# A six-layer local-attention stack on eight cores: the next layer's Wqkv asked for later, behind Wo, W1, W2 and the scores of the middle pass

### Which function is being tuned?

```python
def attn_layer(x, Wqkv, qs, ksc, Wo):
    q, k, v = jnp.split(x @ Wqkv, 3, -1)          # 128 x 3072, 16 heads of 64
    q, k = l2norm(q) * qs, l2norm(k) * ksc
    q, k = rotary(q), rotary(k)                   # with a scale by position
    return local_attention(q, k, v) @ Wo          # windows of 32, each sees itself and the one before

for i in range(6):
    x = attn_layer(shift_tokens(x), Wqkv[i], q_scale[i], k_scale[i], Wo[i]) + x
    x = ffn_layer(shift_tokens(x), ln_g[i], ln_b[i], W1[i], b1[i], W2[i], b2[i]) + x
```

### What was edited?

The three loads of Wqkv for layer L+1 are issued behind those of layer L's Wo, columns, W1 and W2, and they wait in addition for the scores of layer L's middle pass. Number, size and targets of the transfers stay as they are, as does all work on the other engines.

```diff
             def load_qkv(layer):
                 if layer >= 2:
                     sp.wait_ge(fill_mm.sem, max(fill_mm.after((layer - 2, g)) for g in range(3) if (layer - 2, g) in FILLED))
+                    wait(sp, s_mm, (layer - 1, MIDDLE))
...
             load_ffn(0)
             load_qkv(1)
             for layer in range(1, DEPTH):
+                load_out(layer)
+                load_ffn(layer)
                 if layer + 1 < DEPTH:
                     load_qkv(layer + 1)
-                load_out(layer)
-                load_ffn(layer)
```

### What does the profiler show before the change?

The page is one execution under the profiler, slowest core; times in us unless marked ns, Lnnn a source line. Parts: engine busy times, 40 slices in busy tenths (PEclk is TensorE's granted clock), DMA queues, the critical chain, the costliest instruction groups (busy, mean ns, idle before and its releaser), DMA issues.

```text
span 301.1 us, 11255 instructions; the slowest of 8 cores (291.8 to 301.1 us)
## 1 busy us (share of the span) xinstructions
PE 240.9 (80%) x4880; PEld 151.0 (50%) x4880; DVE 205.1 (68%) x416; ACT 182.1 (60%) x352; POOL 135.0 (45%) x114
## 2 busy tenths in 40 slices
PE   6758986986896985787979787796976988877895
PEld 2535442444873461653646545365353665535663
DVE  1497627987559659758788584965858767578624
ACT  1545435775476577576875864766567675683364
POOL 4330474997107803917619381391542708172000
PEclk9985579999588799999999999998799997996699
DMA  5994000000500112005220602206022000310000
GB/s 148 342 337 166 2 1 0 3 4 3 211 2 2 35 41 74 2 13 202 74 75 4 211 2 74 75 2 213 2 72 76 2 4 2 111 38 2 4 2 13
DMA packets 7184, 19.95 MB, mean 66 GB/s; under 512 B 1696, under 2 KB 2784, under 8 KB 7008
## 3 DMA queue, kind: packets, MB, share of 16 engines
q1 hardware_dynamic: 6848, 19.07, 19.5%
q10 hardware_dynamic: 288, 0.17, 0.2%
HBM read 19.14 MB, written 0.10 MB: 64 GB/s over the span
## 4 chain that ended last, share of the span: by engine, by line
PE 52%; DVE 18%; ACT 11%; issue 10%; POOL 5%; DMA 2%; POOLq 1%; DVEq 0%; ACTq 0%
PE ps L733 12%; PE ps L801 6%; PE ps L750 6%; PE ps L823 5%; PE ps L859 5%; PE ps L774 4%; ACT qkT L1034 3%; DVE xmax L1143 3%; POOL by_cos L562 3%; PE ps L667 2%; POOL by_sin L571 2%; DVE raw L1303 2%; DVE row_sum L1289 2%; DMA in_a<-pack_a 2%; PE ps L766 2%
## 5 line engine op out<-in xcount | busy, mean ns | idle before, releaser
L562 POOL TENSOR_TENSOR by_cos<-raw,rot_cos 128x512 f32<-128x512 f32 x41 | 51.9, 1279 | 105.7 <-ACT raw L995 105.7
L733 PE MATMUL ps<-w_qkv,xs 128*32 128x512 f32 (+1 forms) x656 | 66.8, 519 | 13.8 <-DVE xs L1347 6.8
L571 POOL TENSOR_TENSOR by_sin<-by_sin,by_cos 128x512 f32<-128x512 f32 x41 | 51.8, 1277 | 5.9 <-DVE by_sin L1259 4.1
L995 ACT COPY raw<-ps 128x512 f32<-128x512 f32 x41 | 23.9, 584 | 22.6 <-PE ps L733 22.5
L733 PEld LDWEIGHTS ps<-w_qkv,xs 128*32 128x32 f32 x656 | 17.7, 111 | 37.7 <-issue 22.0
L1259 DVE TENSOR_TENSOR by_sin<-ps,rot_sin 128x512 f32<-128x512 f32 x41 | 27.5, 679 | 10.0 <-ACT raw L995 9.8
L1034 ACT COPY qkT<-ps 128x512 f32<-128x512 f32 x41 | 23.4, 586 | 17.2 <-PE ps L750 17.0
L1268 DVE SCALAR_TENSOR_TENSOR by_sin<-ps,by_sin 128x512 f32<-128x512 f32 x41 | 26.7, 686 | 7.2 <-ACT ps L1024 5.2
L750 PE MATMUL ps<-in_a,by_sin 128*128 128x128 f32 x164 | 26.8, 298 | 5.9 <-DVE by_sin L1268 4.3
L801 PEld LDWEIGHTS ps<-raw,v_row 32*64 32x64 f32 x1664 | 20.5, 147 | 17.3 <-DVE raw L1303 15.9
L801 PE MATMUL ps<-raw,v_row 32*64 32x64 f32 (+1 forms) x1664 | 22.2, 248 | 8.6 <-DVE raw L1303 7.7
(11 more groups left out here) (125 smaller groups left out, 386.7 us busy)
## 6 DMA issues: line engine op xcount, KB each, us to landing
w_qkv<-Wqkv SPq DMA_DIRECT2D x18, 512.0 KB, 6.0
w_o<-Wo SPq DMA_DIRECT2D x6, 512.0 KB, 3.3
in_c<-pack_c SPq DMA_DIRECT2D x1, 2048.0 KB, 13.7
w<-W SPq DMA_DIRECT2D x6, 341.0 KB, 3.0
w<-W SPq DMA_DIRECT2D x6, 192.0 KB, 3.2
in_w<-pack_w SPq DMA_DIRECT2D x1, 384.0 KB, 8.0
in_a<-pack_a SPq DMA_DIRECT2D x1, 320.0 KB, 5.7
in_w<-pack_w SPq DMA_DIRECT2D x1, 256.0 KB, 7.3
```

The lines of the kernel that those rows point to most:

```text
L562: nc.gpsimd.tensor_tensor(by_cos[:, slot].rearrange("p (k h d) -> p k h d", k=2, d=HDIM), raw[:, slot].rearrange("p (k h d) -> p k h d", k ...
L571: nc.gpsimd.tensor_tensor(by_sin[:, slot], by_sin[:, slot], by_cos[:, slot], ALU.add).then_inc(rot_done.sem, 1)
L733: mm = nc.tensor.matmul(ps[WIN * q:WIN * q + WIN, FILL[n % 2], width * i:width * i + width], xs[:, WIN * slot:WIN * slot + WIN], weights[: ...
```

### How long did it take before?

| | before |
|---|---|
| time, median of 3 runs | 303.06 us (302.92 to 303.22) |
| time of the profiled execution | 302.93 us |
| its span (core 3, the slowest) | 301.1 us |
| spans of cores 0 to 7 | 292.5, 297.7, 293.3, 301.1, 291.8, 292.8, 296.7, 298.7 us |
| TensorE busy | 240.9 us (80%), 4880 matmuls |
| VectorE, ScalarE, GpSimd busy | 205.1, 182.1, 135.0 us |
| DMA, mean over the span | 66 GB/s |
| chain that ended last, by engine | PE 52%, DVE 18%, ACT 11%, issue 10%, POOL 5%, DMA 2% |
| SyncE issues Wqkv of layers 3, 4, 5 at (core 3) | 134.27, 164.76, 202.66 us |
| SyncE issues W2 of layers 1 to 4 at (core 3) | 114.20, 154.05, 190.11, 228.70 us |
| granted TensorE clock of core 3, 195 to 202 us | 1.00 |
| the same, 208 to 216 us | 0.57 |

### What was predicted before the run?

Bound by a dependent chain through TensorE, VectorE and ScalarE, not weight transfers. Core 3 saves 1.37 + 1.77 us, 301.1 to 298.0; core 7 at 298.7 is then slowest, gain 2.4, so 303.06 becomes 300.7 us, range 297.8 to 304.5.

### Did it help?

Run time went up by 1.2%.

The change makes the kernel slower: the ratio of the times is 1.0123, with a 95% interval of 1.0091 to 1.0155. Over 20 runs each, the median is 306.76 us (302.92 to 312.07) after and 301.76 us (299.5 to 309.71) before. The slowest core is a different one from run to run, and it scatters by several us. A steadier number is the mean of the eight cores' spans, averaged over runs: 295.8 us before (13 runs, 294.5 to 296.6), 299.7 us after (11 runs, 298.5 to 300.6), 3.9 us more. Runs in which one die was over 1% longer at a lower granted clock, or which took over 1.5% more than the fastest of their kernel, are left out of these means and of all ratios, and the profiled execution of after is one of them.

What follows compares the result with a forecast made beforehand.

Steps and rivals of the forecast that it cites:

- bound by its chain and not by weights: Whole kernel: a dependent chain through TensorE, VectorE and ScalarE sets the time; no matmul of the layers waits for a DMA.
- no fill would wait for late weights: Fills of the layers: each moved burst still lands many microseconds ahead of its first fill, so no new wait.
- hold up TensorE's instruction supply: Core 3's scores behind layer 5's burst: TensorE stops 2.31 us for no semaphore, taken for instruction supply held up.
- the burst of layer 5 would be issued 12 us earlier: Core 3: issued at 202.66 us before, it would follow W2 of layer 3 at 190.11, about 12 us earlier.
- the stop of 2.31 us in core 3's scores: Scores right behind layer 5's burst: the stop falls to core 7's 0.94 us, a gain of 1.37 us.
- 1.77 us of clock: Core 3, 16 fill matmuls after the stop: 3.69 us at the lower clock return to 1.92, a gain of 1.77 us.
- the slowest core's gain is the kernel's: Core 3 goes from 301.1 to 298.0 us; core 7 at 298.7 is then slowest and sets the kernel's gain.
- its 2.4 us: Forecast gain of the whole kernel: 301.1 - 298.7 = about 2.4 us, taking 303.06 to 300.7 us.
- the other side: Values stage and fills: the stop reappears and a core loses its clock, 1.37 + 1.77 us more, 306.2 us; slower 0.23.

### Why was the prediction wrong?

The main cause of the outcome: the moved loads of Wqkv, 1.5 MB each and now directly behind W1 and W2, are in flight when TensorE's next 16 KB of instructions are due. The DMA packet of instructions that feeds the end of layer 2's output projection started 0.9 to 4.1 us late on all cores, against 0.0 to 0.3 us before, and TensorE stood still inside the projection for 0.69 to 3.90 us. In the mean of the cores that stretch grew from 2.8 to 4.8 us and its twin in layer 3 from 2.9 to 4.2 us, 3.3 us together, where the mean of the eight cores' spans over the compared runs grew by 3.9. From the 1200th of 4880 matmuls on, the profiled execution took 4.0 us more than that of the kernel before, and 3.5 us of it is TensorE idle with nothing that the profile shows to wait for. With only the loads of layers 3 and 4 moved, those behind these two stops, the mean span was 299.3 us; with the loads of layers 2 to 5 left out it was 294.5 us, against 295.8 us before and 299.7 us after the change.

Point by point:

- That the kernel is bound by its chain and not by weights, and that no fill would wait for late weights: right. No matmul of a layer waits for a DMA after the change either.
- That a burst (the 1.5 MB of one layer's Wqkv) can hold up TensorE's instruction supply: right, and shown. With 27 spacer matmuls (tiny matmuls whose results nobody uses) left out of the changed kernel, the stop kept its place in the instruction stream, matmul 2316 instead of 2317, and moved 26 matmuls further in the work.
- That the burst of layer 5 would be issued 12 us earlier, behind W2 of layer 3 at 190.11 us: wrong. In the loop, layer 5's Wqkv stands behind W2 of layer 4, at 228.70 us before. It was issued at 229.6 us in core 3 instead of 202.66. All four bursts came later, in core 3 those of layers 3 and 4 at 152.7 and 190.2 us instead of 134.27 and 164.76. The row was read right and given to the wrong layer. Moved that far, the burst did leave the place where the prediction wanted it gone, so the gain below failed for another reason.
- That the stop of 2.31 us in core 3's scores was the burst's doing and would come down to 0.94 us: about right for that one core and worth nothing for the kernel. Core 3's stop came down to 1.17 us. In the mean of the eight cores the stop was 1.08 us before and 1.10 us after (0.89 to 1.45), and with all four loads left out it is still 0.62 to 1.21 us. The whole stretch to these scores went from 6.3 to 5.8 us in the mean of the cores, 0.5 us instead of 1.37.
- That core 3 would get back 1.77 us of clock (16 fill matmuls in 1.92 us again instead of 3.69), and that the slowest core's gain is the kernel's: wrong. In the changed kernel core 3 again ran these 16 fill matmuls in 3.64 us at a granted clock of 0.50, and so did three more cores (3.53 to 3.62 us), against two cores before. And being the slowest was core 3's bad luck in one execution: in the runs of the kernel before with times for each core, the slowest core changes from run to run, and the median of 20 runs is 301.76 us instead of the 303.06 that the prediction started from. By that base its 2.4 us would have led to 299.4, further still from the 306.76 measured.
- The step that failed most is the weighing of the other side. The prediction named the true outcome, a stop that reappears where the bursts now run and cores that lose their clock, but gave it 0.23 and reckoned one more stop of 1.37 us and one more slow fill of 1.77 us on one core. What came was a stop in each of two output projections on all eight cores, 0.48 to 3.90 us each, and two more cores with the slow fill. The 306.2 us that it gave for this case is close to the 306.76 measured, but not by these parts. The new places of the bursts were never laid beside TensorE's next packets. From the issue of W1 to the landing of Wqkv 8.6 to 12.9 us pass in layer 2, more than one interval between such packets (39 packets in 301 us, 7.7 us each), so a burst moved there will as a rule meet one.

That the loss comes from the place of these loads is shown. How much each of the four costs is not. With layer 3's load alone put back, its stop was gone, but the ratio to before was 1.0124 on two compared runs, with an interval of 1.0037 to 1.0211 that leaves open whether the time fell. With the loads of layers 3 and 4 put back and those of layers 2 and 5 moved, both new stops were gone and the mean span was still 298.7 us, with a stop of 1.34 to 1.89 us on six cores in the scores of layer 1's last pass.

### What carries over to other kernels?

A weight load that nobody waits for still has a cost when a packet of instructions is due while it is in flight. It seems best placed behind such a packet and ahead of a quiet stretch of TensorE, not in front of hundreds of tiny matmuls; no run here shows a placement that beats the kernel before, and with one more wait ahead of these loads, which sent them several us later still, they met the next packets and the mean of the spans was 303.1 us. An idle time in the middle of a group of equal matmuls, marked "issue", standing at the same matmul on all cores and differing in length from core to core, is the sign of it; count the instructions to the next such place before moving a load, and count again after any edit to TensorE's program. On eight cores, judge by the mean of the spans beside the slowest one, never size a gain by one outlying core, and look at all eight before saying that an effect has gone: one core of this changed kernel has a slow fill, and another has none.

### What did the runs show of the hardware?

- The stops stand on a grid. With matmuls counted from 0 in the order of the program, and over all kernels, those that differ in length from core to core came, among others, at matmuls 1572, 1698, 2317, 2815, 3063, 3188, 3684, 3808, 3932 and 4554; the distances are 126, 619, 498, 248, 125, 496, 124, 124 and 622, about 124.5 or a multiple of it. That is 249 matmuls and weight loads, and with the waits among them close to 258, which is TensorE's 10,070 instructions by the 39 packets that its queue of instructions moves.
- A late packet starts as the burst drains. In all cores of the changed kernel the packet that feeds the end of layer 2's output projection started between 1.9 us before and 0.2 us after the last data packet of the burst. Whether it waits in the DMA engine or is asked for late can't be told from the trace, which has its start alone.
- A late packet can put off the next. Over the eight cores of all eight kernels, where the packet that is due at matmul 1510 started within 0.2 us of it, the next came 3.4 to 5.5 us later. Where it started 0.88 us late or more, the next came 6.4 to 8.6 us later, without any load in flight, and TensorE stopped in the scores at matmul 1698 for 0.72 to 1.89 us. In between, both are seen.
- TensorE runs dry about 55 matmuls after the earliest start of a packet (2262 to 2317). In the scores and values stages 96 matmuls pass in 1.2 us, and a packet alone takes 0.9 to 1.4 us, which fits the stop of 0.6 to 1.2 us that is left there with no load of Wqkv at all.
- A stop can be followed by a lower clock. The 16 fill matmuls behind the scores of layer 3's last pass took 1.92 us or 2.89 to 3.64 us. They were slow in 3 of 24 cores of the kernels without a new stop in layer 3 (before, layers 3 and 4 put back, no loads), in 12 of 24 with one in its output projection (after, layer 3 put back, layers 3 and 4 moved alone), in none of 8 with the spacers left out, where TensorE stops in neither place, and in 8 of 8 with stops of 3.12 to 4.23 us in its scores. In another place, core 6 of the changed kernel had a granted clock of 1.00 over 156 to 166 us and of 0.83 over the 10 us that hold the end of its 3.90 us stop. From the table by stretches (stretch, us, busy time and count of each engine, clock, DMA share, GB/s):

```profile
156.00:166.00 10.00, 6.36 (x202) 3.81 (x201) 8.04 (x14) 5.91 (x12) 6.71 (x6) 1.00 0.72 213
166.00:176.00 10.00, 7.17 (x124) 4.56 (x124) 2.88 (x7) 3.68 (x8) 4.29 (x3) 0.83 0.01 2
```
